# The router of a mixture-of-experts layer: top two by one max of eight and one match_replace

### Which function is being tuned?

```python
gu_s = x2 @ shared_w_gate_up.T
g_s, u_s = jnp.split(gu_s, 2, axis=-1)
shared_out = jax.nn.silu(g_s) * u_s @ shared_w_down.T
logits = x2 @ gate_w.T                      # 128 tokens x 16 experts on a core
probs = jax.nn.softmax(logits, axis=-1)
topk_vals, topk_idx = jax.lax.top_k(probs, 2)
topk_vals = topk_vals / jnp.sum(topk_vals, axis=-1, keepdims=True)
combine = jnp.sum(jax.nn.one_hot(topk_idx, 16) * topk_vals[..., None], axis=1)
gu = jnp.einsum('th,eih->eti', x2, w_gate_up)
g, u = jnp.split(gu, 2, axis=-1)
out_e = jnp.einsum('eti,ehi->eth', jax.nn.silu(g) * u, w_down)
moe_out = jnp.einsum('eth,te->th', out_e, combine)
return moe_out + shared_out
```

### What was edited?

`route` is rewritten. The largest logit, negated by the reduction itself, becomes the bias of the exponential, and the separate subtraction is gone. The exponentials aren't divided by their sum, which cancels in the weights. The two largest come from one `max` of eight; the first two are copied next to constant fillers, and one `match_replace` marks their places in a copy of the shares. Four more steps make `comb`. Pair 0's gate product stands behind the third step after the exponential instead of the fifth. Two memsets at the start of VectorE's program fill the padding, and the constant with the tie-breaking order leaves the constants' load.

```diff
@@ -34,6 +34,9 @@
 NPAIR = (NEXP + HPG) // 2
 SHARED_PAIRS = HPG // 2
 NDOWN = NPAIR // 2
+TOP = 8
+TOP_K = 2
+NO_SHARE, TAKEN = -1.0, -2.0
 EPS = 1e-5
 NEG = -1e30
 NEWTON = 3
@@ -99,7 +102,7 @@
 
 COLUMNS = {}
 for _name, _width in (("cos", P), ("sin", P), ("upto", P), ("causal", P), ("pick", NH), ("dt_bias", NH), ("A_log", NH),
-                      ("gnorm", 1), ("ln_w", KT), ("order", NEXP)):
+                      ("gnorm", 1), ("ln_w", KT)):
     _start = sum(w.stop - w.start for w in COLUMNS.values())
     COLUMNS[_name] = slice(_start, _start + _width)
 NCONST = max(w.stop for w in COLUMNS.values())
@@ -179,8 +182,9 @@
     router_raw = sb("router_raw", [P, KT, NEXP])
     router = sb("router", [P, KT, 2, NEXP], F32R)
     silu, mz = sb("silu", [P, 2, P]), sb("mz", [P, 2, 2, P])
-    logit, share, rest, hit, first_hit, second_hit, comb = (
-        sb(s, [P, NEXP]) for s in ("logit", "share", "rest", "hit", "first_hit", "second_hit", "comb"))
+    logit, picked, comb = (sb(s, [P, NEXP]) for s in ("logit", "picked", "comb"))
+    share, rest = sb("share", [P, NEXP + TOP]), sb("rest", [P, NEXP + TOP])
+    best_shares, chosen = sb("best_shares", [P, TOP]), sb("chosen", [P, TOP])
     route_col = sb("route_col", [P, 8])
 
     proj = [psum(f"ps_proj{i}") for i in range(RING)]
@@ -568,7 +572,7 @@
             position += 1
             if n == 0:
                 act.wait_ge(dve_logit, 1)
-                act.activation(share[:, :], rest[:, :], ACT.Exp).then_inc(act_share, 1)
+                act.activation(share[:, 0:NEXP], logit[:, :], ACT.Exp, bias=route_col[:, 0:1]).then_inc(act_share, 1)
             if n >= 2:
                 high_mz(n - 2)
             gate_silu(n)
@@ -792,39 +796,29 @@
         def route(position):
 
             low_due(position)
-            best, key, v1, v2, both, inverse_sum, sum_exp = (route_col[:, i:i + 1] for i in range(7))
+            minus_best, both, inverse_both = (route_col[:, i:i + 1] for i in range(3))
+            shares = share[:, 0:NEXP]
             dve.wait_ge(pe_logit, 1)
             then(dve.tensor_copy(logit[:, :], ps_score[:, NEXP:2 * NEXP]))
             then(dve.tensor_tensor(logit[:, :], logit[:, :], ps_score[:, 0:NEXP], ALU.add))
-            then(dve.tensor_reduce(best, logit[:, :], AX_X, ALU.max))
-            dve.tensor_scalar(rest[:, :], logit[:, :], best, None, ALU.subtract).then_inc(dve_logit, 1)
+            dve.tensor_reduce(minus_best, logit[:, :], AX_X, ALU.max, negate=True).then_inc(dve_logit, 1)
             low_due(position + 1)
+
             dve.wait_ge(act_share, 1)
-            then(dve.tensor_reduce(sum_exp, share[:, :], AX_X, ALU.add))
-            then(dve.reciprocal(inverse_sum, sum_exp))
-            then(dve.tensor_scalar(share[:, :], share[:, :], inverse_sum, None, ALU.mult))
-            left_over = share
-            for value, one in ((v1, first_hit), (v2, second_hit)):
-                then(dve.tensor_reduce(value, left_over[:, :], AX_X, ALU.max))
-
-                then(dve.scalar_tensor_tensor(out=hit[:, :], in0=left_over[:, :], scalar=value, in1=col("order"),
-                                              op0=ALU.is_equal, op1=ALU.mult))
-                if value is v1:
-                    gate_times_up(0)
-                then(dve.tensor_reduce(key, hit[:, :], AX_X, ALU.max))
-                then(dve.tensor_scalar(one[:, :], hit[:, :], key, None, ALU.is_equal))
-                if value is v1:
-                    then(dve.scalar_tensor_tensor(out=rest[:, :], in0=first_hit[:, :], scalar=-2.0, in1=share[:, :],
-                                                  op0=ALU.mult, op1=ALU.add))
-                    left_over = rest
-            then(dve.tensor_tensor(both, v1, v2, ALU.add))
-            then(dve.reciprocal(both, both))
-            then(dve.tensor_tensor(hit[:, :], first_hit[:, :], second_hit[:, :], ALU.add))
-            then(dve.tensor_tensor(hit[:, :], hit[:, :], share[:, :], ALU.mult))
-            then(dve.tensor_scalar(comb[:, :], hit[:, :], both, None, ALU.mult))
+            then(dve.max(best_shares[:, :], shares))
+            then(dve.tensor_copy(chosen[:, 0:TOP_K], best_shares[:, 0:TOP_K]))
+            then(dve.match_replace(rest[:, :], chosen[:, :], share[:, :], TAKEN))
+            gate_times_up(0)
+            then(dve.tensor_tensor(both, chosen[:, 0:1], chosen[:, 1:2], ALU.add))
+            then(dve.reciprocal(inverse_both, both))
+            then(dve.scalar_tensor_tensor(out=picked[:, :], in0=rest[:, 0:NEXP], scalar=TAKEN, in1=shares,
+                                          op0=ALU.is_equal, op1=ALU.mult))
+            then(dve.tensor_scalar(comb[:, :], picked[:, :], inverse_both, None, ALU.mult))
 
 
         dve.memset(eps[:, :], EPS).then_inc(eps_ready, 1)
+        then(dve.memset(share[:, NEXP:], NO_SHARE))
+        then(dve.memset(chosen[:, TOP_K:], NO_SHARE))
         dve.wait_ge(ld_x, 16)
         normalise(0)
         low(0, 0)
@@ -1416,8 +1410,7 @@
              "upto": (query >= key).astype(np.float32), "causal": np.where(query >= key, 0.0, NEG).astype(np.float32),
              "pick": np.tile(np.eye(NH, dtype=np.float32), (P // NH, 1)),
              "dt_bias": np.tile(a["L0_attn_dt_bias"], (P, 1)), "A_log": np.tile(a["L0_attn_A_log_bias"], (P, 1)),
-             "gnorm": a["L0_attn_gnorm_w"].reshape(P, 1), "ln_w": a["L0_xattn_ln_weight"].reshape(KT, P).T,
-             "order": np.tile(np.arange(NEXP, 0, -1, dtype=np.float32), (P, 1))}
+             "gnorm": a["L0_attn_gnorm_w"].reshape(P, 1), "ln_w": a["L0_xattn_ln_weight"].reshape(KT, P).T}
     shared["const"] = np.concatenate([const[name] for name in COLUMNS], axis=1)
 
     mask = np.ascontiguousarray(a["mask_BxSxS2_bk0"]).view(np.int32)
```

### Where does the old version spend its time?

The page is one execution under the profiler, slowest core; times in us unless marked ns, Lnnn a source line. Parts: engine busy times, 40 slices in busy tenths (PEclk is TensorE's granted clock), DMA queues, the critical chain, the costliest instruction groups (busy, mean ns, idle before and its releaser), DMA issues.

```text
span 323.9 us, 4363 instructions; the slowest of 8 cores (315.0 to 323.9 us)
## 1 busy us (share of the span) xinstructions
PE 300.6 (93%) x1419; PEld 245.1 (76%) x1419; DVE 280.6 (87%) x415; ACT 238.9 (74%) x440; POOL 98.7 (30%) x127
## 2 busy tenths in 40 slices
PE   6788987979999999999999999999999998699996
PEld 2566766867788787888888888888887875578885
DVE  3499998979889798698897989789899998999993
ACT  4389984957759577796889877777788696768760
POOL 1121078558585585640003213122133000000000
PEclk9979999998888888888888888888899999989999
DMA  6999998595585956869599997878669775869910
GB/s 161 302 353 343 334 318 285 199 298 192 197 292 189 289 189 211 286 221 294 201 298 309 325 350 249 274 272 290 241 218 306 260 230 185 264 233 299 321 53 32
DMA packets 13414, 82.31 MB, mean 254 GB/s; under 512 B 1744, under 2 KB 2256, under 8 KB 3920
## 3 DMA queue, kind: packets, MB, share of 16 engines
q1 hardware_dynamic: 13392, 82.04, 76.7%
HBM read 81.77 MB, written 0.26 MB: 253 GB/s over the span
## 4 chain that ended last, share of the span: by engine, by line
PE 47%; DVE 21%; POOL 17%; issue 7%; DMA 3%; ACT 3%; SPq 1%; POOLq 0%; DVEq 0%; ACTq 0%
DVE w_low L595 11%; PE ps_proj L119 9%; PE ps_proj L121 9%; PE ps_proj L120 9%; POOL ssq L1010 5%; PE ps_turn L1140 5%; POOL ssq L1012 4%; DMA raw<-in_v 3%; POOL ssq L1006 3%; PE ps_out L119 3%; PE ps_out L120 3%; PE ps_out L121 3%; POOL ssq L1008 3%; POOL z L1015 3%; PE ps_score L1241 2%
## 5 line engine op out<-in xcount | busy, mean ns | idle before, releaser
L595 DVE TENSOR_TENSOR w_low<-raw,w_high 128x1024 fp32r<-128x1024 f32 x150 | 184.9, 1268 | 6.1 <-ACT w_high L314 6.0
L314 ACT ACTIVATE w_high<-raw 128x1024 fp32r<-128x1024 f32 x150 | 150.1, 1066 | 9.5 <-DMA raw<-in_v 3.2
L119 PE MATMUL ps_proj<-w_high,xt_high 128*128 128x512 f32 x152 | 66.3, 436 | 4.9 <-DVE w_low L595 3.9
L121 PE MATMUL ps_proj<-w_high,xt_low 128*128 128x512 f32 x152 | 63.6, 418 | 0.0
L120 PE MATMUL ps_proj<-w_low,xt_high 128*128 128x512 f32 x152 | 63.4, 417 | 0.0
L119 PEld LDWEIGHTS ps_proj<-w_high,xt_high 128*128 128x128 f32 x152 | 31.3, 206 | 13.3 <-DVE w_low L595 5.7
L121 PEld LDWEIGHTS ps_proj<-w_high,xt_low 128*128 128x128 f32 x152 | 31.3, 206 | 6.9
L120 PEld LDWEIGHTS ps_proj<-w_low,xt_high 128*128 128x128 f32 x152 | 31.4, 207 | 5.6
L119 PE MATMUL ps_out<-w_high,left_high 128*128 128x512 f32 x76 | 33.2, 437 | 0.0
L1022 POOL TENSOR_TENSOR pos_bar<-pos,bar 128x512 f32<-128x512 f32 x8 | 10.7, 1337 | 69.2 <-DVE prob L729 68.7
L120 PE MATMUL ps_out<-w_low,left_high 128*128 128x512 f32 x76 | 31.5, 414 | 0.0
(11 more groups left out here) (221 smaller groups left out, 498.6 us busy)
## 6 DMA issues: line engine op xcount, KB each, us to landing
raw<-in_gu SPq DMA_DIRECT2D x10, 1024.0 KB, 7.2
raw<-in_q SPq DMA_DIRECT2D x8, 1024.0 KB, 7.7
raw<-in_gate SPq DMA_DIRECT2D x8, 1024.0 KB, 7.3
raw<-in_o SPq DMA_DIRECT2D x8, 1024.0 KB, 6.0
raw<-in_xk SPq DMA_DIRECT2D x8, 1024.0 KB, 6.7
raw<-in_xv SPq DMA_DIRECT2D x8, 1024.0 KB, 6.2
raw<-in_xq SPq DMA_DIRECT2D x8, 1024.0 KB, 7.3
raw<-in_xo SPq DMA_DIRECT2D x8, 1024.0 KB, 7.0
```

The source lines that it names most:

```text
L119: pe.matmul(out, lh, rh, start=first, stop=False)
L121: return pe.matmul(out, ll, rh, start=False, stop=last)
L314: act.activation(w_high[:, c % SPLIT, half(h), :], raw[:, c % RAW, half(h), :], ACT.Copy).then_inc(act_high, 1)
L595: dve.tensor_tensor(w_low[:, c % SPLIT, half(h), :], raw[:, c % RAW, half(h), :], w_high[:, c % SPLIT, half(h), :].bitcast(F32), ALU.subtr ...
```

### How long did it take before?

| | before |
|---|---|
| time, median of 3 runs | 321.19 us (320.48 to 321.67) |
| profiled execution, slowest core | 323.9 us |
| its 8 cores | 315.0 to 323.9 us |
| PE / PEld busy | 300.6 us (93%) / 245.1 us (76%) |
| DVE busy | 280.6 us (87%), 415 instructions |
| ACT busy | 238.9 us (74%) |
| POOL busy | 98.7 us (30%) |
| mean granted clock, core 3 / core 1 | 0.897 / 0.978 |

### What happened to the run time?

Change in run time: -0.6%.

The changed kernel takes 319.03 us (median of 4 runs, 317.96 to 319.68) against 320.97 us before (4 runs, 320.48 to 321.67). The ratio is 0.994 with a 95% interval of 0.992 to 0.996, so it is 1.2 to 2.6 us faster.

What follows compares the result with a forecast made beforehand. TensorE was taken to set the last stage's end, held up by waits for VectorE. Gains of 0.7 us where the clock falls and up to 1.6 us elsewhere gave an expected 1.4 us: 319.8 us, range 318.4 to 321.3 us.

Steps and rivals of the forecast that it cites:

- The greater chance, 0.53: Whole kernel: chance of a time within 0.5% of before; faster by over 0.5% had 0.40, slower 0.07.
- Price of the new instructions: VectorE's router: `max` and `match_replace`, which no row showed, taken at 0.23 us each like the other steps.
- Reason for 0.2 us of it: Before the router's exponential: dropping the subtraction brings the gate product about 0.2 us earlier, as silu's table load follows that exponential.
- Two waits added: Last stage, full clock: 0.7 us off TensorE's first wait plus 0.86 us before the first down product, up to 1.6 us.
- the first term: TensorE's wait before pair 0's turn: gate product 0.46 us earlier plus about 0.2 us from the dropped subtraction, together 0.7 us.
- the second term: TensorE's wait before the first down product, core 1: VectorE's lead of 2.3 plus 0.2 us gains only the 0.86 us waited.
- Cores whose clock falls gain less: Last stage: 0.7 us where TensorE's clock falls, since 0.83 of its clock hid VectorE's lateness; up to 1.6 us elsewhere.
- The rest of VectorE's lead buys nothing: Last stage, behind the first down product's wait: TensorE stays full to the end, so VectorE's further lead gains nothing.
- The way to a slower kernel: Router: `max` and `match_replace` cost 1 us each instead of 0.23, gate product 1 us later than before, time 322.0 us.

### Why was the prediction right in its time and half right in its reasons?

**The main cause.** VectorE does 2.3 us less in the router (from the first step behind the exponential to the end of `comb` 1.85 us instead of 4.15) and starts it 0.26 us earlier. In the last stage (router and experts, ten gate-and-up chunks and five down products) TensorE first waits for VectorE's product of silu and up half of pair 0, called the gate product here, and later for the low part of what the first down product takes. Everything up to the second half of the first down product hangs on VectorE's total work: before, its operand was there for a start at +18.15 us counted from the stage's first product; after, VectorE has it at +15.68 us and TensorE comes to it only at +16.24 us. From then on TensorE is the limit, and its last product starts at +46.85 instead of +48.74 us, 1.9 us earlier. With eleven steps of 0.2 us put back behind the gate product, which stayed early, the last product was at +48.71 us again. All this is on cores whose TensorE kept its full clock; the others follow below.

**The direction and the time.** Forecast were 319.8 us and a gain of 1.4 us, measured were 319.03 us and 1.9 us (1.2 to 2.6). The forecast lay between what I gave for cores whose clock falls (0.7 us) and for the others (1.6 us). Measured in the trace are 0.6 and 1.9 us. The time is that of the slowest core, and a core of either kind can be the slowest, so a change of the whole time anywhere from 0.6 to 1.9 us follows from the last stage. The median lies at the upper end of that. The 1.4 us was a choice between the two with no working behind it, and that the median fell on the gain of a core with full clock is in part luck: which kind of core was the slowest in the timed executions is not known, and in both profiled ones it was a core whose clock fell. The greater chance, 0.53, stood on a change within 0.5%; measured were 0.6% (0.4 to 0.8%).

**Price of the new instructions: right.** I took `max` and `match_replace` at 0.23 us a step like the others. `max` and the copy took 0.20 us from start to start, `match_replace` 0.28 us with its value load. The gate product came 0.71 us earlier and TensorE's wait shrank from 2.68 to 1.96 us, against a forecast of 0.7 us. The Trainium skill, "VectorE: DVE Perf Modes", section "The TRN2 errata", gives (N + 151)/0.96 ns for a VectorE addition of N fp32 elements a partition, checked there at N = 512 and 2048; an estimate from it at N = 16 is 174 ns. The trace agrees with 0.17 us for the router's addition of 16 elements, and shows the same for `max` of 16 and the replacement in 24.

**Reason for 0.2 us of it: wrong.** The prediction said that the dropped subtraction helps because silu's table load follows the exponential. Silu wasn't what the gate product waited for: it ended at 279.48 us and the product started at 280.85 us, and after the change at 272.96 against 273.80 us. The gain comes from VectorE itself: from the first copy of the logits to the start of the next weight chunk it is 0.49 us instead of 0.75.

**Two waits added: the sum held for this change, the first term by itself would not.** The forecast took 0.7 us off the first wait and 0.86 us off the wait before the down product, and those came off: 2.69 and 0.86 us before, 1.96 us and none after. But it counted the first as safe and only the second as VectorE's lead, and that is the wrong way round where the clock is full. On the kernel before, moving the gate product ahead of all router steps cut the first wait from 2.68 to 1.51 us, and the second half of the down product still started at +18.14 us and the last product at +48.73 us: the 1.1 us were worth nothing. The shorter first wait pays there only because VectorE's total shrank too. In the change both came together, which is why the sum still came near.

**The size of the second term: too small.** The 0.86 us are idle time alone. The down product as a whole took 3.98 us before on a core with full clock and takes 2.88 us after, 1.1 us less: the 0.24 us beside the idle time I take for the restart of an emptied pipeline, which no run separates. With the 0.7 us ahead and about 0.2 us between pair 0's turn and the down product, that makes 2.0 us behind it, of which 1.9 us are left at TensorE's last product, where I had 1.6.

**Cores whose clock falls gain less: right.** TensorE's clock was at the 1.2 GHz level for about 3 us behind the first wait on half of the cores, before and after. Such a core gained 0.6 us, since it was too late itself to meet VectorE's lateness at the down product; there the shorter first wait alone paid. What I didn't see is that the change leaves this loss of about 1.55 us (+48.40 against +46.85) standing. The runs tie it to TensorE's idling: with the gate product put first, on either kernel, the wait was 1.54 us or less and no core's clock fell behind it, and with eight matmuls of zeros in the 1.97 us wait none of eight fell either, though the kernel without them was not profiled beside it.

**"The rest of VectorE's lead buys nothing": right, but little is left.** Three more steps, 0.61 us, delayed TensorE by 0.07 us. With the gate product put first in the changed kernel the first wait fell by 0.7 us more, and the last product came 0.31 us earlier, as VectorE was the limit again at +15.67 us.

**The way to a slower kernel: priced by the wrong step.** The prediction had `max` and `match_replace` at 1 us each lead to 322.0 us. By its own terms the gate product would come 2 x 0.77 - 0.7 = 0.8 us later, not 1 us, and 322.0 us fits the 0.8. But VectorE would still be 1 us ahead in total. An estimate from the rows: its operand for the second half of the down product would be there at 15.68 + 1.54 = +17.2 us, and TensorE would come to it at 16.24 + 1.54 = +17.8 us, still about 0.4 us before the +18.15 us of the kernel before. So on a core with full clock even that case would not have been slower.

### What carries over to other kernels?

Where one engine's chain of small steps lies between pieces of its bulk work, look for the point behind which the other engine never waits again, and compare that engine's total work up to there: a wait ahead of it may only be moved. On cores with full clock moving it gained nothing in the kernel before, and 0.31 us of 0.7 in the changed one. For steps as small as these count instructions: VectorE's steps on 1 to 24 elements took 0.18 to 0.28 us each from start to start, whatever they did, so 7 instead of 17 gave 2.3 us. The Trainium skill has for chained VectorE instructions "Minimize op *count*, not sems" ("VectorE: DVE Perf Modes", section "Rules for kernel authors"); the traces here show the count, and no run here the semaphores. And a wait that remains can cost more than its length, so ask what the clock does behind it.

### What did the runs show of the hardware?

- TensorE's granted clock fell to the 1.2 GHz level directly behind the wait for pair 0's gate product on 15 of 32 cores where TensorE had stood idle for 1.91 to 2.69 us (before, after, with eleven and with three more steps), and on none of 32 where it had for 0.2 to 1.54 us (gate product first, on both kernels and once more, and with the eight matmuls). It cost 1.55 us of the stage in the changed kernel and 0.3 us in the one before, where VectorE's lateness hid the rest. The Trainium skill, "TensorE: Matmul & The Clock Gate", section "What's actually happening", has TensorE's clock at 1.2 GHz when it has been idle and at 2.4 GHz when busy; the trace agrees in both levels. Of cores with the same wait only some fell, and no run here shows what tells them apart.
- A third value, 0.81, stood for 5 to 20 us at a time on a whole die, and in the execution with three more steps on all eight cores; it left and came back while TensorE stayed busy. The Trainium skill, on the same page, section "Seeing it yourself", tells of a limit on peak current that takes a die to 13/16 of the clock; 13/16 is 0.8125, so the level agrees, and no run here shows the cause.
- ScalarE's exponential of 128x16 took 0.31 us with a column as its bias and 0.22 us without, so the folded subtraction gave 0.09 us back on ScalarE.
- The last store of 128 KB took 1.7 to 1.9 us to land on most cores and 2.7 to 3.5 us on others, in one execution on all four cores with a full clock; the 1.1 us and more that this cost are over three times the 0.31 us that the edit of that execution had gained.
